# Routing of a Mamba + mixture-of-experts kernel: rows ordered by token block, and the last tokens' logits made in place by the matmul engine

**Profile.** One profiled execution on the slowest core, in us unless ns is written; L12 is line 12 of the kernel. 1 busy time (PEld: TensorE's weight loads), 2 busy tenths in 40 slices (PEclk: granted clock), 3 DMA queues, 4 the chain that ended last, 5 costly groups with the idle time before them and its releaser, 6 DMA issues.

```text
span 690.9 us, 12862 instructions
## 1 busy us (share of the span) xinstructions
PE 611.2 (88%) x4108; PEld 476.0 (69%) x4108; DVE 556.6 (81%) x893; ACT 520.2 (75%) x1012; POOL 581.4 (84%) x413
## 2 busy tenths in 40 slices
PE   8689999999899999989999998999989994599981
PEld 6347677767677677767768677867768783589971
DVE  5658999999999989989999999999989985813320
ACT  3699989999999999999999999999977622112220
POOL 5179999999999999999999999998979972177775
PEclk9989999999999999999999999999999998599996
DMA  4241433236145323724441353325134203446731
GB/s 102 82 153 62 158 111 131 63 118 207 59 150 156 121 68 105 219 72 142 115 148 51 136 176 116 120 73 162 62 121 158 96 1 92 133 144 201 228 106 32
DMA packets 60025, 82.08 MB, mean 119 GB/s; under 512 B 14845, under 2 KB 40738, under 8 KB 59958
## 3 DMA queue, kind: packets, MB, share of 16 engines
q1 hardware_dynamic: 56400, 74.79, 34.1%
q0 software_dynamic: 2608, 6.21, 3.0%
q10 hardware_dynamic: 950, 0.27, 0.2%
HBM read 69.75 MB, written 11.72 MB: 118 GB/s over the span
## 4 chain that ended last, share of the span: by engine, by line
POOL 59%; issue 20%; PE 12%; DVE 3%; DMA 2%; POOLq 1%; ACTq 0%; SPq 0%; ACT 0%; DVEq 0%
POOL h L852 30%; POOL h L866 19%; PE ps L603 3%; PE ps L590 3%; POOL u L839 3%; POOL fac L881 1%; POOL out_dram L399 1%; POOL lnp L813 1%; POOL rstd L888 1%; PE ps L1652 1%; PE ps L610 1%; POOL cq L876 1%; PE ps L570 1%; DMA b0b<-b_d 1%; PE ps L563 1%
## 5 line engine op out<-in xcount | busy, mean ns | idle before, releaser
L1376 DVE TENSOR_TENSOR_SCAN h<-ps,h 128x902 f32<-128x902 f32 x204 | 320.0, 1609 | 21.5 <-ACT ps L993 12.6
L852 POOL TENSOR_TENSOR h<-u,scr 128x1280 f32<-128x1280 f32 x104 | 283.5, 2742 | 2.4
L1768 PEld LDWEIGHTS ps<-h,ident 128*128 128x128 f32 x1632 | 224.7, 190 | 21.8 <-issue 17.3
L1768 PE MATMUL ps<-h,ident 128*128 128x160 f32 x1632 | 231.0, 300 | 1.1 <-issue 0.8
L1102 ACT ACTIVATE z<-dtb,asc 128x240 f32<-128x240 f32 (+3 forms) x432 | 201.5, 536 | 0.1
L993 ACT ACTIVATE ps<-z 128x820 f32<-128x820 f32 (+1 forms) x208 | 137.9, 688 | 21.7 <-DVE h L1376 18.0
L866 POOL TENSOR_TENSOR h<-h,scr 128x1280 f32<-128x1280 f32 (+1 forms) x52 | 138.1, 2656 | 0.7 <-DVE h L1392 0.7
L1427 DVE TENSOR_TENSOR h<-h,ps 128x640 f32<-128x640 f32 (+1 forms) x155 | 87.9, 578 | 0.5 <-issue 0.2
L1652 PE MATMUL ps<-xnT,wT 128*128 128x488 f32 x144 | 72.1, 612 | 0.0
L1003 ACT ACTIVATE sqb<-h 128x208 f32<-128x208 f32 x102 | 45.0, 442 | 26.3 <-DVE h L1376 23.5
L391 POOL DMA_INDIRECT z<-rows_d,gidx x32 | 32.8, 1026 | 32.5 <-DVE gidx L510 23.0
(11 more groups left out here) (203 smaller groups left out, 811.4 us busy)
## 6 DMA issues: line engine op xcount, KB each, us to landing
scr<-b_d SPq DMA_DIRECT2D x52, 640.0 KB, 4.7
scr<-c_d SPq DMA_DIRECT2D x52, 320.0 KB, 4.3
z<-in_L_ffn_w_dram SPq DMA_DIRECT2D x32, 256.0 KB, 3.6
xx_d<-xx SPq DMA_DIRECT2D x8, 256.0 KB, 2.0
xxr<-xx_d SPq DMA_DIRECT2D x8, 256.0 KB, 2.6
rows_d<-h2b SPq DMA_DIRECT2D x16, 120.0 KB, 2.1
rows_d<-xxr SPq DMA_DIRECT2D x16, 120.0 KB, 2.2
out_dram<-xxr SPq DMA_DIRECT2D x16, 120.0 KB, 2.6
```

What stands on the lines that cost most here:

```text
L852: pool.tensor_tensor(hr[:, hf * RH:(hf + 1) * RH, 1:SLOT].rearrange("p (n b) t -> p n b t", b=B), us.unsqueeze(1).to_broadcast([P, NST, B, ...
L1376: dve.tensor_tensor_scan(hs, region(G)[:, 0:(r1 - r0) * SLOT], hs, 0.0, ALU.mult, ALU.add).then_inc(gscan, 1)
L1768: pe.matmul(ps[:, YB, 0:H * BS], ident[:], hr[:, :, n * B:(n + 1) * B, 0:SEG], start=(n == 0), stop=False)
```

**Old kernel.**

| | before |
|---|---|
| median of 3 runs | 693.81 us (693.71 to 693.98) |
| profiled execution | 692.75 us |
| span of its profile | 690.9 us |
| busy PE (matmul) | 611.2 us, 88% |
| busy DVE (VectorE) | 556.6 us, 81% |
| busy ACT (ScalarE) | 520.2 us, 75% |
| busy POOL (GpSimd) | 581.4 us, 84% |
| chain that ended last, by engine | POOL 59%; issue 20%; PE 12%; DVE 3%; DMA 2% |

**Task.**

```python
x = x + _L0_attn_ref(_layernorm(x), ...)      # recurrence over the 512 steps
x = x + _L0_ffn_ref(_layernorm(x), Wg, w1, w2)
# _L0_ffn_ref: xr is (4096, 128), E = 16, C = 256
gate = jax.nn.softmax(xr @ Wg, axis=-1)       # the 16 logits of a token
idx = jnp.argmax(gate, axis=1)
gates_s = jnp.take_along_axis(gate, idx[:, None], axis=1)[:, 0]
onehot = jax.nn.one_hot(idx, E, dtype=jnp.int32)
loc = jnp.sum((jnp.cumsum(onehot, axis=0) - 1) * onehot, axis=1)
valid = loc < C
dispatched = jnp.zeros((E, C + 1, d)).at[idx, jnp.minimum(loc, C)].set(xr)[:, :C]
h = jax.nn.relu(jnp.einsum('ecm,emf->ecf', dispatched, w1))
expert_out = jnp.einsum('ecf,efm->ecm', h, w2)
combined = expert_out[idx, jnp.minimum(loc, C - 1)] * (gates_s * valid)[:, None]
```

**Modification.** Row p of `lga` no longer holds tokens in plain order. Rows go by block of 32 steps first and by sequence second: row 8g + b holds steps 32g to 32g+31 of sequence b. So the last 128 steps of all sequences (blocks 12 to 15) are rows 96 to 127. Their transposed inputs are copied by ScalarE from windows 6, 7 and 8 into `lateT`, in row order; after the last copy PE makes the 32 rows' logits by 32 small matmuls, one for each of a row's tokens, straight into partitions 96 to 127 of two PSUM banks, and ScalarE copies each bank into `lga`. The first 96 rows come from DRAM by eight DMAs, one for each sequence, issued in the last segment ahead of the stores of window 7's rows. The stores of the last two windows' logits, and their matmuls and copies, are gone. `tri` and the rows' first token numbers are made by VectorE from a table that GpSimd writes at the start.

```diff
+        TG = 4
+        EARLY = P - TG * B
+        lateT = sb("lateT", [P, NT, TG, B])
+        LATE = (YB, PA)
...
-        def act_tail(act):
+        def act_tail(act, evac_logits):
             act.wait_ge(iol_ready, 1)
             act.copy(iofull, ...).then_inc(full_ready, 1)
+            evac_logits()
             act.wait_ge(em_ready, 1)
...
         def route_consts(dve, n):
-            dve.tensor_copy(part1, sidx[:, 0:1])
+            dve.wait_ge(ord_ready, 1)
+            step(dve.tensor_copy(ordf, ordi[:]))
+            step(dve.tensor_tensor(own, ordf, ident[:], ALU.mult))
+            step(dve.tensor_reduce(part1, own, AX_X, ALU.add))
+            dve.tensor_scalar(tri[:], ordf, part1, None, ALU.is_gt)
             dve.memset(keep, 1.0)
...
-            dve.wait_ge(ld_lg, 16)
+            dve.wait_ge(ld_lg, 16 * B)
+            dve.wait_ge(late_ready, 2)
             step(dve.tensor_reduce(mx, v3(lga), AX_X, ALU.max))
...
+            def load_lg():
+                sp.wait_ge(bm_done, H * NSEG)
+                sp.wait_ge(st_lg, 32 * (NWIN - 2))
+                early = lg_d.rearrange("(b g k) e -> b g (k e)", b=B, k=NT)
+                for b in range(B):
+                    sp.dma_start(lga[b:EARLY:B, :], early[b, 0:EARLY // B]).then_inc(ld_lg, 16)
...
+                if S + 1 == NSEG:
+                    load_lg()
                 if s == (3 if w == NWIN - 1 else 4) and w >= 1:
                     store_out(w - 1, WIN)
-            store_lg(NWIN - 2, WIN)
-            store_lg(NWIN - 1, T - WIN * (NWIN - 1))
-            sp.wait_ge(st_lg, 32 * NWIN)
-            sp.dma_start(lga, lg_d.rearrange("(p k) e -> p (k e)", p=P)).then_inc(ld_lg, 16)
             store_out(NWIN - 1, T - WIN * (NWIN - 1))
...
-            pool.memset(tri[:], 1.0) ... pool.affine_select(out=tri[:], ...)
-            pool.iota(sidx[:], [[0, NT]], base=NT, channel_multiplier=NT)
+            pool.iota(ordi[:], [[NT, P // B], [T, B]], base=NT, channel_multiplier=0).then_inc(ord_ready, 1)
...
+            def evac_late(o, src):
+                if o < NWIN - 2:
+                    act.wait_ge(h2T_ready, o + 1)
+                else:
+                    act.wait_ge(h2T_done, o + 1)
+                by_b = src.rearrange("p (b r) -> p b r", b=B)
+                t0 = WIN * o
+                for g in range(TG):
+                    a = max(t0, T - (TG - g) * NT)
+                    e = min(t0 + WIN, T - (TG - 1 - g) * NT)
+                    if a < e:
+                        k = a - T + (TG - g) * NT
+                        ins = act.copy(lateT[:, k:k + e - a, g, :].rearrange("p k b -> p b k"),
+                                       by_b[:, :, 3 + a - t0:3 + e - t0])
+                ins.then_inc(late_in, 1)
+
+            def evac_logits():
+                for m in range(2):
+                    act.wait_ge(late_done, m + 1)
+                    if m == 0:
+                        act.wait_ge(bm_done, H * NSEG)
+                    n = NT * E // 2
+                    act.copy(lga[EARLY:P, m * n:(m + 1) * n], ps[EARLY:P, LATE[m], 0:n]).then_inc(late_ready, 1)
...
+                if w == NWIN - 1 and s == 1:
+                    evac_late(NWIN - 3, h2T[:].rearrange("p i m -> p (i m)"))
+                if w == NWIN - 1 and s == 3:
+                    evac_late(o, bank(PB))
...
-            evac_h2T(NWIN - 1)
-            act_tail(act)
+            evac_late(NWIN - 1, bank(CBANK[1]))
+            act_tail(act, evac_logits)
...
             route_consts(dve, steps_of_routing)
-            evac_lg(NWIN - 2)
-            evac_lg(NWIN - 1)
             dve_tail(dve, steps_of_routing)
...
+            def route_late():
+                pe.wait_ge(late_in, 3)
+                pe.wait_ge(x1_done, NWIN)
+                for m in range(2):
+                    for k in range(m * NT // 2, (m + 1) * NT // 2):
+                        c0 = (k - m * NT // 2) * E
+                        ins = pe.matmul(ps[EARLY:P, LATE[m], c0:c0 + E], lateT[:, k].rearrange("p g b -> p (g b)"), wg_s[:],
+                                        start=True, stop=True)
+                    ins.then_inc(late_done, 1)
...
                     turn_h2(o)
                     turn_h2(NWIN - 1)
-                    route(o, S)
                     continue
...
-            route(NWIN - 1, NSEG)
+            route_late()
             pe_tail(pe)
```

More of the change, by code:

```diff
@@ L250, in residual @@
             return (xx, xnb) if o == NWIN - 1 else (xxr, h2b)
[L252 to L264, removed]
         def place_of(S):
             return S // SPW, S % SPW
-        xnT_h2 = xnT[:].rearrange("p b t -> p (b t)").rearrange("p (i m) -> p i m", m=P)
-        lg_last = thx[:, 1, 0:TILES * E].rearrange("p (i e) -> p i e", e=E)
         rstd_last = lnp[:, 0, :]
@@ L342, in mamba_moe @@
         iol, o = take(dAf, o, P)
+        ordf, o = take(dAf, o, P)
+        own, o = take(dAf, o, P)
         empty, o = take(dAf, o, NS)
         gs, o = take(dAf, o, NS)
+        assert o <= RING * (NST + NP) * BS
         tot = bst[:].rearrange("p i c -> p (i c)")[:, 0:E]
@@ L349, in mamba_moe @@
         row0 = sb("row0", [P, 1], I32)
+        ordi = sb("ordi", [P, P], I32)
+        lateT = sb("lateT", [P, NT, TG, B])
         PRE, SLOTS, GATES = 0, 6, 7
+        LATE = (YB, PA)
         ld_lg = sem("ld_lg")
@@ L357, in mamba_moe @@
         scattered = sem("scattered"); row0_ready = sem("row0_ready"); first_gather = sem("first_gather")
+        late_in = sem("late_in"); late_done = sem("late_done"); late_ready = sem("late_ready"); ord_ready = sem("ord_ready")
         rt = sem("rt"); em_ready = sem("em_ready"); ex_done = sem("ex_done")
@@ L733, in store_lg @@
                                 ap=[[E, n], [2 * T * E, TILES], [1, E]])
-                    sp.dma_start(d, logits(o)[q * GRID + 3:q * GRID + 3 + n, :, :]).then_inc(st_lg, 16)
+                    sp.dma_start(d, lgb[q * GRID + 3:q * GRID + 3 + n, :, :]).then_inc(st_lg, 16)
+            def load_lg():
[4 more added lines that the diff above has]
+                    sp.dma_start(lga[b:EARLY:B, :], early[b, 0:EARLY // B]).then_inc(ld_lg, 16)
             store_xx(0)
@@ L907, in _ @@
             ln_pool_first()
[L908 to L911, removed]
             pool.iota(iota_i[:], [[1, P]], base=0, channel_multiplier=0).then_inc(const_pool, 1)
-            pool.iota(sidx[:], [[0, NT]], base=NT, channel_multiplier=NT).then_inc(const_pool, 1)
+            pool.iota(ordi[:], [[NT, P // B], [T, B]], base=NT, channel_multiplier=0).then_inc(ord_ready, 1)
             pool.iota(row0[:], [[0, 1]], base=0, channel_multiplier=0).then_inc(row0_ready, 1)
@@ L1080, in evac_h2T @@
                 act.wait_ge(h2T_done, o + 1)
-                if o < NWIN - 1:
-                    at_least(act, lg_done, o)
-                act.copy(turned(o)[:].rearrange("p i m -> p (i m)"), bank(PB if o < NWIN - 1 else CBANK[1])).then_inc(h2T_ready, 1)
+                at_least(act, lg_done, o)
+                act.copy(h2T[:].rearrange("p i m -> p (i m)"), bank(PB)).then_inc(h2T_ready, 1)
+            def evac_late(o, src):
[20 more added lines that the diff above has]
+                    act.copy(lga[EARLY:P, m * n:(m + 1) * n], ps[EARLY:P, LATE[m], 0:n]).then_inc(late_ready, 1)
             tanh_at = {}
@@ L1214, in _ @@
                     evac_xT(v2)
-                if s == (3 if w == NWIN - 1 else 4) and out_:
+                if s == 4 and out_:
                     evac_h2T(o)
+                if w == NWIN - 1 and s == 1:
+                    evac_late(NWIN - 3, h2T[:].rearrange("p i m -> p (i m)"))
+                if w == NWIN - 1 and s == 3:
+                    evac_late(o, bank(PB))
                 if S + 1 < NSEG:
@@ L1456, in evac_lg @@
                 dve.wait_ge(lg_done, o + 1)
[L1457 to L1460, removed]
+                at_least(dve, st_lg, 32 * o)
+                dve.tensor_copy(lgb[:].rearrange("p i e -> p (i e)"), ps[:, YB, LCOL:LCOL + TILES * E]).then_inc(lg_ready, 1)
             dve.wait_ge(const_dve, 2)
@@ L1723, in route @@
                 pe.wait_ge(h2T_ready, o + 1)
[L1724 to L1727, removed]
+                pe.wait_ge(h0_ready, S + 1)
+                pe.wait_ge(yg_done, S - 1)
                 for i in range(TILES):
-                    ins = pe.matmul(ps[:, bk, c0 + i * E:c0 + (i + 1) * E], turned(o)[:, i, :], wg_s[:], start=True, stop=True)
+                    ins = pe.matmul(ps[:, YB, LCOL + i * E:LCOL + (i + 1) * E], h2T[:, i, :], wg_s[:], start=True, stop=True)
                 ins.then_inc(lg_done, 1)
+            def route_late():
[7 more added lines that the diff above has]
+                    ins.then_inc(late_done, 1)
             def norm_sum(k):
```

**Estimate beforehand.** It took the chain from the last transpose through the reduction and GpSimd's gathers as the bound; copy 0.37, matmuls 3.2, second copy 0.37 and hand-overs 0.25 make 4.2 us for 7.75, saving 3.5: 690.3 us, range 689.3 to 691.7.

**After the run.** The kernel needs nearly the same time, 0.49% less.

The changed kernel takes 690.43 us (median of 6 runs, 689.15 to 690.92) against 693.76 us for the kernel before (6 runs, 692.82 to 694.88): ratio 0.9951, 95% interval 0.994 to 0.9962. That is 3.3 us less, inside the range and in the forecast direction. The profiled execution took 689.15 us with a span of 687.4 us.

A forecast was written before the change was run, and what follows sets the result against it.

The forecast's parts named there:

- a microsecond saved before the reduction reaches the end whole: From routing's first reduction to the end: one chain through gidx and GpSimd's gathers and scatters, so savings arrive almost whole.
- the reduction waits for the logits alone: Before routing's first reduction: VectorE's four new steps finish the constants about 1 us later, near 581, still before the logits.
- the eight early loads are off the path: Before routing: the eight loads go out near 563 us and have ten microseconds to land.
- The matmuls' term: After the last copy to the late rows: 32 f32 matmuls, 64 passes at 0.059 us, 2.6 to 3.8 us, say 3.2.
- The last copy: Ahead of the late matmuls: half as wide as the copy of 0.59 us, so near 0.37 us.
- The strongest way to the other side: Late matmuls: narrow weights buy no speed, 64 passes at 0.132 us take 8.4 us; about 695.5 us; slower given 0.05.
- its saving of 3.5 us: From the last transposes' end to routing's first reduction: 4.2 us in place of 7.75.

**Why the prediction was right, and where its sum was not.**

Main cause of the measured gain: the last tokens' logits no longer go to DRAM and back before routing can start. From the end of the last transposes to routing's first reduction it took 7.75 us in the kernel before; it takes 3.42 us in the changed one when the matmul engine has its full clock and 4.81 when it has half (7.67 in a second trace of the kernel before). The median went from 693.76 to 690.43 us, 3.3 less (ratio 0.9951, interval 0.994 to 0.9962), and two more comparisons gave 0.9952 and 0.9936.

- **That a microsecond saved before the reduction reaches the end whole.** Right. From the first reduction to the end of the span it was between 104.9 and 105.1 us in all fourteen traces, of every kernel, whether the reduction came at 581 or at 591 us. Routing, the list of token numbers and GpSimd's gathers and scatters, which follow each other with gaps of 0.3 us, moved as one piece.
- **That the reduction waits for the logits alone.** Right, with little to spare. The constants that VectorE makes just before it grew from 2.63 to 3.46 us (forecast: about 1 us later) and ended 0.76 us ahead of the reduction. Making each of the last tokens' matmuls twice brought the gain down from 0.5 to 0.2 per cent (ratio 0.9978), so the matmuls are on the chain.
- **That the eight early loads are off the path because they go out early.** Right, and without it nothing is gained. With the loads issued behind the stores of the window before the last, the kernel took 694.29 us against 693.67 before: the reduction waited for the last load, 9.45 us after the transposes. The eight loads are issued one after the other, 0.70 us each.
- **The matmuls' term.** Wrong in size. The 32 matmuls of the last tokens stand as 64 passes in the trace, and their time was put at 2.6 to 3.8 us, say 3.2; they took 2.20 at the full clock and 3.59 at half. A pass with 32 weight columns was put on a straight line between one with 8 columns (0.041 us) and one with 128 (0.132), which gave 0.059 us at the upper end. Two steps of this failed. Both anchors were short groups, of 16 and of 8 passes, divided by their count, so that the 0.19 and 0.26 us that a single pass lasts weighed on them: from one start to the next it is 0.031 us with 8 columns and 0.11 with 128. And there is no straight line between them: at the full clock a pass with 32 columns takes 0.032 us, as much as one with 8. With wide weights the pass costs by its columns, and at half clock from 32 on: 0.054 us with 32, 0.107 with 64 and 0.213 with 128. The Trainium skill says the same (TensorE: Matmul & The Clock Gate, section LDWEIGHTS (loading the stationary operand)): the load's time goes by the columns and not by the rows. Its formula, columns over 1.2 in ns, gives estimates of 27 ns for 32 columns and 107 for 128. The traces show 32 and 112 ns at the full clock, near it, and 54 and 213 at half, twice it; no run here varied the rows.
- **The last copy.** Wrong in size. It was put at 0.37 us, the time of another copy of 256 columns, and took 0.61. The three copies of 256 columns into the same buffer took 0.60 to 0.66 us. They write neighbouring tokens 32 places apart, for the new order; that this is the cause was not tested.
- **The strongest way to the other side**, that narrow weights buy no speed. It fell: 32 columns do cost less than 128. Its price was real: with 128 columns in nearly all of these matmuls the kernel took 699.5 us against 694.5 before, slower by 0.8 per cent.
- **What the forecast had not seen.** The clock: with the same program the 64 passes took 2.20 us in two traces, at a granted clock of 1.00, and 3.59 in a third, at 0.50. The forecast's 3.2 us lies between the two, and its saving of 3.5 us between the two that the traces show, 4.33 and 2.94 (7.75 less 3.42 and less 4.81). So it is in part luck that the median came within 0.2 us of the forecast: the wrong size of a pass fell between these two, and the copy that was put too short offset a part of it at the full clock. Which clock the executions without a trace had is not known.
- **What looked like a cost and was none.** In the first pair of traces the recurrence before routing ended 0.77 us later in the changed kernel. Unedited repetitions ended the transposes at 577.77 and 578.28 us for the changed kernel, and at 580.72 for the one before (578.21 in its first trace): scatter of single executions, more than the 0.77 us in question. No added copy or load of the change was seen to delay the recurrence; with three traces and two, a small delay is not excluded.

The row order by itself saves nothing: the kernel before with the new order alone took 694.48 us against 693.67 (ratio 1.002, 1.0004 to 1.0036), since its load, in an order that jumps between sequences, takes 3.44 us for 2.76. Its constants end later too; what that costs by itself isn't shown, since the last logits' matmuls ended as late in the one trace, at half clock. It pays only because it gathers the last tokens of all sequences in one quarter of the partitions, where the matmul engine can write them directly, and lets everything else be loaded early.

**What to carry to other kernels.**

When the last results of a stage must be spread over partitions before the next can start, look for an order of rows that puts the late ones into a block that a matmul can write in place; the early ones can then be loaded before the stage ends, and the last store and load leave the chain. Issue those loads ahead of every store that waits for late work on the same queue: behind such stores the gain here was gone. Price small matmuls from one start to the next, in a long group and near the width that you will use, not by short groups divided by their count. If the engine has been waiting shortly before, write down the price at both clocks.

**What the runs showed of the hardware.**

- The granted clock of the matmul engine can fall while the engine is busy without a gap. In the kernel with 128 weight columns it was busy 1.00 of each microsecond from 580 to 584 us; the clock was 1.00 in the first two, 0.85 in the third and 0.50 after that, to the end of the passes at 590.6 us. Before that the engine had waited in short gaps from 577 to 580 us (busy 0.66, 0.41 and 0.31 us of each). Ahead of the last transposes the kernels have three matmuls whose only use is to keep the engine busy. Leaving them out was followed, in the one trace taken, by 0.50 from 578 us on, and it stayed there through the 64 passes with 32 columns. With them in place the clock was 1.00 through these passes in two executions of one program and 0.50 in another. The Trainium skill (TensorE: Matmul & The Clock Gate, section What's actually happening) has the number of matmuls at the low clock, before it rises, vary between runs of one kernel. The traces show the like for the fall.
- Executions of one program differed by up to 2.5 us before routing: the last transposes of the kernel before ended at 578.21 and 580.72 us. The difference came in a few single steps of 0.8 to 1.5 us at particular segments. So a difference of 1 us between single traces of two kernels says nothing by itself; trace each more than once.
